# Thirty empty TensorE instructions per layer, so that a layer is a whole number of 256-instruction fetches

## The chip, the cores and the metric

The kernel runs as one program on all eight cores of a Trainium2 chip. The metric is the device time of the slowest core, in microseconds. Each core has a TensorE (matrix multiplication; its weight loads are shown as an engine of their own, PEld), a VectorE (DVE), a ScalarE (ACT), a GpSimd (POOL) and a SyncE (SP), each with its own stream of instructions, held together by semaphores.

## The reference

The program is a sandwich of four parts: a recurrent attention (a delta rule over 16 heads), a stack of six transformer layers with attention in local windows, a linear attention, and a mixture of experts. The change lies in the second part. Each of its six layers computes, in float32:

```python
def attn_layer(x, Wqkv, qs, ksc, Wo):
    q, k, v = (sh(t) for t in jnp.split(x @ Wqkv, 3, -1))   # 16 heads of 64
    q = l2norm(q) * qs
    k = l2norm(k) * ksc
    q = q * cos * scale + rotate_half(q) * sin * scale
    k = k * cos * inv + rotate_half(k) * sin * inv
    out = local_attention(q, k, v)     # windows of 32, each looking at itself and the one before
    return out.transpose(0, 2, 1, 3).reshape(b, n, INNER) @ Wo

def ffn_layer(x, g, bln, W1, b1, W2, b2):
    xn = (x - mu) / jnp.sqrt(var + 1e-05) * g + bln
    a, gate = jnp.split(xn @ W1 + b1, 2, -1)
    return a * jax.nn.gelu(gate, approximate=False) @ W2 + b2
```

with 1,024 tokens of width 128 on a core, in residual form, layer after layer.

## The kernel before, in words

The 1,024 tokens are cut into 8 blocks of 128 (`NJ = 8`), and the six layers run as one line of 48 blocks, s = 0 to 47 (block s belongs to layer s // 8). Each engine works through a list `pair(k)`, written out by hand, that holds two blocks' worth of steps; the blocks in one list differ, so that the stages of several blocks overlap in time (software pipelining), and `for k in PAIRS` emits it without any branch. The order on each engine is thus fixed, and semaphores alone decide when an instruction may go.

On TensorE a pair holds, for each of two blocks: projections of q, k and v in three split products (`project`, line 1307), turns of q and k (`turn_qk`, line 1338), the window scores (`scores`, line 1354: 128 matmuls of 64x32 by 64x64 in one loop, each with its weight load, 256 instructions in a row with no wait between), the turns of the probabilities (`turn_p`, line 1368), the products with the values (`pv`, line 1386), the output projection (`out_proj`, line 1400: `NP = 8` float32 matmuls of 128x128, each in two passes, so 16 loads and 16 matmuls), and the steps of the feed-forward net (`ff_turn`, `ff_back`, `ff_up`, `ff_down`, lines 1411 to 1451). In the list, `scores(2k-3)` stands near the head, `scores(2k-2)` behind `out_proj(2k-4)`, and `out_proj(2k-3)` close to the end; so `scores(s+2)` is the first score loop after `out_proj(s)` for an odd s.

The waits: `take(bank, ...)` (line 1297) waits until the last reader of an accumulator bank is done; `project` (line 1304) and `turn_p` (line 1378) wait for weights and for probabilities, and others stand ahead of the first matmul of a step. A matmul carries one wait itself. Where more are due they become semaphore instructions of their own on TensorE, and the trace files them under the line that issued them, as `PEldq EVENT_SEMAPHORE`. The semaphore `scored` counts finished score loops.

Of the kernel before, what the change touches and what calls it, by code (L numbers as in the profile page):

```python
# [956 lines left out]
def stage_b(nc, sem_of, banks, first, XA, identf, Wqkv, Wo, W1, W2, rot_dram, mask_dram, split, vectors_dram, front, small):  # L957
# [13 lines left out]
    NJ = T // P  # L971
# [3 lines left out]
    NP = H // 2  # L975
# [13 lines left out]
    with ExitStack() as ctx:  # L989
# [59 lines left out]
        scored, masked, max_ready, ps_shifted, sm_shifted, exped, p_summed, rinv_ready, p_normed = (  # L1049
            sem("scored"), sem("masked"), sem("max_ready"), sem("ps_shifted"), sem("sm_shifted"), sem("exped"), sem("p_summed"),  # L1050
            sem("rinv_ready"), sem("p_normed"))
# [238 lines left out]
        def _(pe):  # L1290
            read, begun = {}, set()

            def take(bank, *value):

                key = id(bank)
                if key in read:
                    pe.wait_ge(*read[key])
                read[key] = value
# [73 lines left out]
            def pv(s, h):  # L1372
# [14 lines left out]
                                           start=True, stop=True)  # L1387
                mm.then_inc(pv_mm, 1)

            def out_proj(s):  # L1390

                if not is_block(s):
                    return
                l = s // NJ
                if s % NJ == 0:
                    pe.wait_ge(ff_in[l % 2], 16 * FF_LOADS * (l // 2 + 1))
                pe.wait_ge(ot_copied, 2 * s + 2)
                take(PO[0], attn_added, s + 1)
                for p in range(NP):
                    mm = pe.matmul(PO[0][:, 0:P], wo[:, l % 2, p, :], OT[:, p, :], start=(p == 0), stop=(p == NP - 1))  # L1400
                mm.then_inc(wo_mm, 1)

            def ff_turn(f):
# [50 lines left out]
            def pair(k):  # L1454
# [16 lines left out]
                turn_qk(2 * k - 2, 3)  # L1471
                v_proj(2 * k - 1, 0)
                out_proj(2 * k - 4)
                scores(2 * k - 2)
                qk_proj(2 * k, 0)
# [13 lines left out]
                v_proj(2 * k, 0)  # L1489
                ff_up(k - 3, 2)  # L1490
                out_proj(2 * k - 3)
                qk_proj(2 * k + 1, 0)
                v_proj(2 * k, 1)
# [1291 lines left out]
```

## Time and profile before

| | us |
|---|---|
| median of three runs | 1051.61 |
| the runs | 1051.2, 1051.61, 1119.41 |
| the profiled execution | 1052.02 |
| its span on the slowest core (core 0) | 1050.2 |
| spans of the eight cores | 1047.4 to 1050.2 |
| busy on core 0: VectorE, TensorE, GpSimd, ScalarE | 906.5, 865.0, 828.1, 758.3 |

The span runs from the first to the last instruction; what the execution takes beyond it is start and end. The stack of six layers lies from about 200 to 925 us of the span. Busy time is the sum over instructions that do work; matmuls overlap, and semaphore instructions are not counted. The trace's times of start are on the clock of the span.

### The profile page before, as it was taken

To read this page: it belongs to the slowest core of one execution; us is meant where nothing else is said; L and a number is where in the kernel's file an instruction comes from. 1 tells how busy PE (TensorE), PEld (TensorE's weight loads), DVE (VectorE), ACT (ScalarE), POOL (GpSimd) and SP (SyncE) were. 2 spreads that over 40 slices of the span, in tenths; PEclk is the share of its full clock that TensorE was granted. 3 is DMA by queue.
4 is the path that set the end of the run, shared out by engine and by line. 5 is a ranking of instruction groups with operands and counts; after the bars stand their busy time and mean duration, and the time that the engine had idled before them with its cause. 6 is when DMAs were issued, how large, how long until landed. Compare 5 with 4: busy or idle time off the path is not lost. (4 is left out here: it accounts for less than half of the span.)

```text
span 1050.2 us, 34348 instructions; the slowest of 8 cores (1047.4 to 1050.2 us)
## 1 busy us (share of the span) xinstructions
PE 865.0 (82%) x13247; PEld 734.3 (70%) x13247; DVE 906.5 (86%) x2292; ACT 758.3 (72%) x1631; POOL 828.1 (79%) x819
## 2 busy tenths in 40 slices
PE   3234114799999999999999999999999999867696
PEld 3133012588788878888878888778888788755596
DVE  8997998899899988999999999889999899546534
ACT  4245233788788978988888888788888789755343
POOL 3985769899899998999999999889999899600000
PEclk8558555899999999999999999999999999987799
DMA  3002100061012122111221121121221021003000
GB/s 83 0 1 71 40 8 22 27 170 56 14 58 63 57 67 66 44 44 58 77 76 54 58 72 47 49 63 47 77 77 57 14 68 55 25 11 101 1 1 11
DMA packets 43005, 52.24 MB, mean 50 GB/s; under 512 B 5918, under 2 KB 29276, under 8 KB 42716
## 3 DMA queue, kind: packets, MB, share of 16 engines
q1 hardware_dynamic: 42844, 50.04, 16.4%
q8 instruction: 107, 1.75, 0.7%
q14 instruction: 54, 0.44, 0.1%
HBM read 24.07 MB, written 0.79 MB: 24 GB/s over the span
## 5 line engine op out<-in xcount | busy, mean ns | idle before, releaser
L1189 POOL TENSOR_TENSOR b_qk<-b_qk,b_m 128x512 f32<-128x512 f32 x192 | 245.6, 1285 | 4.5 <-DVE b_m L1800 4.5
L1198 POOL TENSOR_TENSOR b_qk<-b_qk,b_rn 128x512 f32<-128x512 f32 x192 | 199.2, 1050 | 2.6 <-DVE b_rn L1847 2.6
L1809 DVE TENSOR_REDUCE b_ss<-b_sq 128x8 f32<-128x512 f32 x192 | 128.2, 678 | 9.0 <-ACT b_sq L1519 8.3
L1622 ACT COPY b_PTz<-Z 64x512 f32<-64x512 f32 x192 | 111.2, 579 | 21.9 <-PE Z L1368 20.1
L1338 PE MATMUL Z<-zero_ident,b_qk 128*128 128x128 f32 x768 | 117.3, 281 | 1.7 <-issue 0.8
L1338 PEld LDWEIGHTS Z<-zero_ident,b_qk 128*128 128x128 f32 x768 | 94.9, 145 | 24.5 <-POOL b_qk L1198 4.0
L1233 POOL TENSOR_TENSOR b_Sm<-b_Sm,b_rinv 128x512 f32<-128x512 f32 x96 | 100.5, 1047 | 8.3 <-DVE b_rinv L1904 8.2
L1386 PE MATMUL PV_PO<-b_PTz,b_VS 128*64 128x64 f32 x1536 | 96.9, 226 | 1.7 <-ACT b_PTz L1622 1.3
L1400 PEld LDWEIGHTS PV_PO<-b_OT,b_wo 128*128 128x128 f32 x768 | 93.0, 192 | 5.2 <-ACT b_OT L1635 1.2
L1400 PE MATMUL PV_PO<-b_OT,b_wo 128*128 128x128 f32 x768 | 93.7, 275 | 1.4 <-ACT b_OT L1635 1.1
L1386 PE MATMUL PV_PO<-b_PTz,b_V 128*64 128x64 f32 x1536 | 93.5, 222 | 0.0
L1386 PEld LDWEIGHTS PV_PO<-b_PTz,b_VS 128*64 128x64 f32 x1536 | 77.9, 137 | 18.5 <-issue 16.3
L1519 ACT ACTIVATE b_sq<-PT_PQ 128x512 f32<-128x512 f32 x96 | 56.8, 591 | 46.5 <-PE PT_PQ L1307 45.8
L1354 PE MATMUL PT_PS<-b_kT,b_qT 64*32 64x64 f32 x3072 | 73.0, 226 | 8.3 <-issue 8.3
L1386 PEld LDWEIGHTS PV_PO<-b_PTz,b_V 128*64 128x64 f32 x1536 | 78.3, 138 | 0.0
L1354 PE MATMUL Z<-b_kT,b_qT 64*32 64x64 f32 x3072 | 72.1, 225 | 5.8 <-issue 4.4
L1354 PEld LDWEIGHTS Z<-b_kT,b_qT 64*32 64x32 f32 x3072 | 63.3, 105 | 13.8 <-issue 9.6
L1796 DVE TENSOR_TENSOR b_qk<-Z,b_tab 128x512 f32<-128x512 f32 x96 | 64.9, 676 | 7.2 <-ACT b_sq L1519 5.1
L1796 DVE TENSOR_TENSOR b_qk<-PT_PQ,b_tab 128x512 f32<-128x512 f32 x96 | 65.8, 685 | 5.6 <-issue 3.2
L1354 PEld LDWEIGHTS PT_PS<-b_kT,b_qT 64*32 64x32 f32 x3072 | 62.3, 105 | 9.1 <-issue 9.1
L1211 POOL TENSOR_TENSOR b_Sm<-b_Sm,b_mx 128x512 f32<-128x512 f32 x48 | 50.3, 1047 | 22.8 <-DVE b_mx L1877 22.4
L1897 DVE TENSOR_REDUCE b_rs<-b_Sm 128x8 f32<-128x512 f32 x96 | 65.0, 677 | 2.0 <-ACT b_Sm L1611 1.8
(377 smaller groups left out, 2767.4 us busy)
## 6 DMA issues: line engine op xcount, KB each, us to landing
b_VS<-b_V SPq DMA_DIRECT2D x96, 192.0 KB, 2.6
raw<-in_L_ffn_Wqkv_dram SPq DMA_DIRECT2D x48, 192.0 KB, 2.8
b_VS<-b_V SPq DMA_DIRECT2D x96, 64.0 KB, 2.6
b_wo<-in_L_ffn_Wo_dram SPq DMA_DIRECT2D x24, 128.0 KB
b_w<-in_L_ffn_W_dram SPq DMA_DIRECT2D x12, 170.5 KB
a_X<-in_L_attn_x_dram SPq DMA_DIRECT2D x2, 512.0 KB, 4.2
b_rot<-in_rot_dram SPq DMA_DIRECT2D x1, 1024.0 KB, 6.7
raw<-in_L_ffn_W_dram SPq DMA_DIRECT2D x4, 256.0 KB, 2.9
```

Of the source, the lines that this page charges most:

```text
L1189: pool.tensor_tensor(x, x, m2[:, c % 2, :], ALU.add).then_inc(summed, 1)
L1198: pool.tensor_tensor(x, x, rn[:, s % 2, 8 * c:8 * c + 8].unsqueeze(2).broadcast_to([P, 8, DH]), ALU.mult)\
L1233: pool.tensor_tensor(x, x, rinv[:, s % 2, 8 * h:8 * h + 8].unsqueeze(2).broadcast_to([P, 8, HALF]), ALU.mult)\
L1338: mm = pe.transpose(PT[g % 2][:, p * P:(p + 1) * P], qk[:, s % 2, (4 * g + p) * P:(4 * g + p + 1) * P], identf[:, :])
L1354: mm = pe.matmul(PS[a][lo:lo + WIN, P * c + HALF * u:P * c + HALF * u + HALF], qT[r, s % 2, 2 * c + b, WIN * w:WIN * w + WIN], kT[r, 2 * c ...
L1386: mm = pe.matmul(out[:, i], v, PTz[:, a, 2 * h + p // 2, i, p % 2, :, :].rearrange("p u t -> p (u t)"), start=True, stop=True)
L1400: mm = pe.matmul(PO[0][:, 0:P], wo[:, l % 2, p, :], OT[:, p, :], start=(p == 0), stop=(p == NP - 1))
L1519: act.activation(sq[:, c % 2, :], PQ[c % 2][:, :], ACT.Square).then_inc(squared, 1)
L1622: ins = act.copy(PTz[r, h, :, :, :, u, :].rearrange("p c i b t -> p (c i b) t"), PT[h][r, :].rearrange("p (c t) -> p c t", t=WIN))
L1796: dve.tensor_tensor(qk[:, s % 2, c * 512:(c + 1) * 512].rearrange("p (h d) -> p h d", d=DH), src, ctab, ALU.mult)
L1809: dve.tensor_reduce(ss[:, 8 * c:8 * c + 8, 0], sq[:, c % 2, :].rearrange("p (h d) -> p h d", d=DH), AX.X, ALU.add)\
L1897: dve.tensor_reduce(rs[:, 8 * h:8 * h + 8], half_of(s, h), AX.X, ALU.add).then_inc(p_summed, 1)
```

## The change

A helper issues 2n waits for a count that was reached long before, and the output projection of the fourth block of each layer (s % 8 == 3) calls it with n = 5 behind each of its matmuls but the last two; in the first layer behind each but the last. That is six fills of ten waits in layers 1 to 5 and seven in layer 0.

```diff
+            def fill(n):
+
+
+                for _ in range(2 * n):
+                    pe.wait_ge(scored, 1)
+
             def out_proj(s):
 
                 if not is_block(s):
@@
                 take(PO[0], attn_added, s + 1)
                 for p in range(NP):
                     mm = pe.matmul(PO[0][:, 0:P], wo[:, l % 2, p, :], OT[:, p, :], start=(p == 0), stop=(p == NP - 1))
+                    if s % NJ == 3 and p < NP - (2 if s > NJ else 1):
+                        fill(5)
                 mm.then_inc(wo_mm, 1)
```

## Rows read from the trace of the kernel before

**Rows 1.** The DMA queues: packets, MB, share of 16 engines

```profile
q8 instruction: 107, 1.75, 0.7%
```

**Rows 2.** Stretches: length; PE, PEld, DVE, ACT, POOL busy (x); clock, DMA share, GB/s

```profile
350.00:375.00 25.00, 25.00 (x447) 21.73 (x446) 24.30 (x58) 22.14 (x49) 24.86 (x26) 1.00 0.20 60
258.58:380.67 122.09, 119.92 (x2089) 103.23 (x2088) 115.30 (x257) 106.72 (x222) 117.75 (x113) 0.99 0.17 51
```

**Rows 3.** One line's instructions, 258.58 to 380.67 us: ns min/median/max, first, last start

```profile
L1297 PEldq EVENT_SEMAPHORE  x124: 51/51/1022, 259.0 to 379.3; - x124
L1304 PEldq EVENT_SEMAPHORE  x6: 51/51/760, 280.9 to 292.4; - x6
L1378 PEldq EVENT_SEMAPHORE  x16: 51/51/51, 272.1 to 376.5; - x16
```

**Rows 4.** Timeline: weight loads of the output projection, blocks 3, 5, 7

```profile
258.59 1.97 PEld L1400 LDWEIGHTS PV_PO<-b_OT,b_wo 128*128 128x128 f32 x16
292.01 1.97 PEld L1400 LDWEIGHTS PV_PO<-b_OT,b_wo 128*128 128x128 f32 x16
321.57 1.97 PEld L1400 LDWEIGHTS PV_PO<-b_OT,b_wo 128*128 128x128 f32 x16
```

**Rows 5.** Waits of the weight loads, 258.58 to 925 us: total us, times, longest

```profile
PEld Z L1354 <- issue: 9.5, 24, 2.4
PEld PT_PS L1354 <- issue: 9.1, 5, 2.4
```

**Rows 6.** Timeline of TensorE around 268 us: start, length, idle time before

```profile
266.69 0.22 PE L1354 MATMUL Z<-b_kT,b_qT 64*32 64x64 f32 x1
268.87 0.31 PE L1354 MATMUL PT_PS<-b_kT,b_qT 64*32 64x64 f32 x1 [1.97 <-issue]
```

**Rows 7.** Weight loads of line 1354, 265.5 to 267.5 and 387.6 to 389.1 us

```profile
L1354 PEld LDWEIGHTS Z<-b_kT,b_qT x56: 102/106/107, 265.6 to 266.6; 64*32 64x32 f32 x56
L1354 PEld LDWEIGHTS PT_PS<-b_kT,b_qT x54: 102/106/107, 265.6 to 266.6; 64*32 64x32 f32 x54
...
L1354 PEld LDWEIGHTS Z<-b_kT,b_qT x63: 102/106/107, 387.6 to 388.8; 64*32 64x32 f32 x63
L1354 PEld LDWEIGHTS PT_PS<-b_kT,b_qT x62: 102/106/107, 387.7 to 388.8; 64*32 64x32 f32 x62
```

**Rows 8.** DMA: instruction packets starting 262.4 to 266.4, then 266.4 to 266.5 us

```profile
DMA packets 0, 0.00 MB, mean 0 GB/s; under 512 B 0, under 2 KB 0, under 8 KB 0
...
q8 instruction: 1, 0.02, 59.1%
```

**Rows 9.** Stretches behind two gaps, columns as in rows 2

```profile
268.87:272.28 3.41, 3.41 (x29) 2.84 (x30) 2.73 (x5) 1.63 (x4) 2.55 (x3) 0.50 0.00 0
543.40:546.80 3.40, 3.37 (x41) 2.75 (x43) 2.92 (x5) 2.33 (x5) 2.32 (x3) 1.00 0.03 5
```

**Rows 10.** Timeline: loop scores(11) and what follows; a wait at line 1338

```profile
238.04 0.27 PE L1338 MATMUL Z<-zero_ident,b_qk 128*128 128x128 f32 x1
238.66 0.49 PE L1338 MATMUL Z<-zero_ident,b_qk 128*128 128x128 f32 x3 [0.36 <-issue]
...
357.96 0.24 PE L1354 MATMUL Z<-b_kT,b_qT 64*32 64x64 f32 x1
...
360.34 0.59 PEld L1338 LDWEIGHTS Z<-zero_ident,b_qk 128*128 128x128 f32 x4
```

**Rows 11.** Semaphore instructions near 257.2, 264.1, 265.5, 272.1, 272.2 us

```profile
L1297 PEldq EVENT_SEMAPHORE  x1: 51/51/51, 257.2 to 257.2; - x1
L1297 PEldq EVENT_SEMAPHORE  x1: 51/51/51, 264.1 to 264.1; - x1
L1297 PEldq EVENT_SEMAPHORE  x1: 51/51/51, 265.5 to 265.5; - x1
L1378 PEldq EVENT_SEMAPHORE  x1: 51/51/51, 272.1 to 272.1; - x1
L1297 PEldq EVENT_SEMAPHORE  x1: 51/51/51, 272.2 to 272.2; - x1
```

## The prediction

> **What bounds the kernel now.** I read the DMA queues first, because the change speaks of fetches. One queue carries instructions: 107 packets, 1.75 MB [rows 1], so about 16,400 bytes a packet. Then the table by stretch [rows 2]. The change sits in the six-layer attention stage, about 200 to 925 us. In 350 to 375 us TensorE is busy all 25.00 us and GpSimd 24.86: two engines at the bound. Between the output projections of blocks 3 and 11, one layer apart, TensorE is busy 119.92 of 122.09 us.
>
> That same row counts a layer: 2,088 weight loads and 2,089 matmuls, and as each matmul has one weight load, one of the two falls on an edge; with 146 semaphore instructions [rows 3] it is 2 x 2,088 + 146 = 4,322 TensorE instructions. 4,322 = 16 x 256 + 226, and 226 + 30 = 256.
>
> Where do the lost microseconds sit? The starts of the output projection, two blocks apart, give 292.01 - 258.59 = 33.42 us, then 321.57 - 292.01 = 29.56 [rows 4]. So a pair of blocks costs 29.56 us undisturbed, and some pairs cost about 4 more. From block 3 on, eight of the pairs are longer than 30 us; their excess over 29.56 adds up to 24 us (five are 33.4 to 33.9, one 31.7, two 30.4 and 30.3; rows 4 show the first of them and an undisturbed pair). The waits say what they are: 9.5 us in 24 and 9.1 us in 5 waits at the score matmuls of line 1354, the longest 2.4 us, released by "issue", that is by no other engine [rows 5]. The first: 266.69 to 268.87 us, inside one run of 256 score instructions [rows 6]. Of that run 56 + 54 = 110 weight loads came before the gap, of the next layer's gap at 388.8 us 63 + 62 = 125 [rows 7]. Two instructions per load: the gaps stand 220 and 250 instructions into the run, exactly 30 apart. That is what a boundary every 256 instructions does when a layer is 30 short of a multiple. Just before the first gap no instruction packet starts from 262.4 to 266.4 us, and one starts at 266.4 to 266.5 and takes 0.95 us (59.1% of 16 engines in 0.1 us) [rows 8]. TensorE stops at 266.7 because it has used up its instructions, and resumes 268.87 - 267.4 = 1.46 us after the packet ended. After that gap the granted clock is half (0.50, the 1.2 GHz level) for 3.41 us; in the gap at 543.4 us it stays 1.00 [rows 9]. Half speed for 3.41 us is 1.7 us of work. 2.2 + 1.7 = 3.9 is the 33.42 - 29.56.
>
> A rule of the Trainium skill (Runtime: NRT & Kernel Launch, Instruction fetch mechanics) speaks against the change: the sequencer fetches the next 256-instruction page while it executes the current one, so that crossing is mostly hidden. The gap of 2.18 us at a crossing disagrees here; what the rule would make of the change is the last rival below.
>
> **The change part by part.** Removed: the drift. Every boundary from block 3 on falls somewhere else, so I take the whole 24 us out and price the new places.
>
> New places. Counting onwards in program order, the first layer's 35 empties move the boundary from 220 to 185 instructions into the run scores(8l+5), the first after the filled projection, and 30 per layer then hold it there. Two bursts on, one block apart each, the boundaries fall 205 into scores(8l+6), then 127, 147, 71, 91, and 15 into scores(8l+11), 35 into the next. In the trace, runs with the boundary 30 to 186 instructions in lose nothing in themselves (I went through all 46 of them by position); the trouble is at the ends.
>
> (1) scores(8l+11), boundary at 15. The fetch of the block after it can start only once TensorE is past the boundary, and this block is short of time: the run starts at 357.96 us, and the instruction that will then be the next boundary, a weight load of line 1338, runs at 360.34 [rows 10], 2.38 us later. A packet starts about 0.9 us into a run (266.45 - 265.56 [rows 7, 8]), takes 0.95 and needs 1.46 more: 3.3 us. Stall 0.9; the longer packets in the trace would make it 1.4. Nearest case: a boundary 20 into a run stalled line 1338 from 238.04 to 238.66, 0.62 us [rows 10], with five more instructions of room. I take 1.0, five times (blocks 11 to 43): 5.0 us.
>
> (2) scores(8l+5), boundary at 185. This is the uncertain one. The crossing ahead of it now lies in the filled projection, 71 instructions ahead of the run, in code with a semaphore instruction every seven to thirteen. There, the packet before the gap of 268.87 waited 4 us after its crossing at 262.42 and started just when the run did. But that crossing was only 36 instructions ahead. Bounds: no stall, if the packet starts at the crossing or soon after, as it does in most other places; and 2.4 us and the clock, as now. Between them: the packet starts once some 60 instructions have passed, at the semaphore instruction ahead of the last one before the run. Those two stand at 264.1 and 265.5 us [rows 11], 1.38 apart. Then the packet starts about 0.4 us ahead of the run, ends at +0.55, and the block runs at +2.0; TensorE wants it at 185/256 of the run's 1.27 us, +0.92. Stall 1.1 us. A stall of that size, nearer to the 0.62 us row than to 2.18, I expect without a fall of the clock. Six times: 6.6 us.
>
> (3) scores(8l+6) at 205: between 186, where the trace shows no stall, and 240, where cores lose up to 0.6. I take 0.1, six times: 0.6.
>
> (4) The empties themselves. Each fill is ten waits on something long done. The instruction holds two waits and the following matmul takes one, so a fill is five semaphore instructions. Two in a row start at 272.1 and 272.2 us, the records 0.11 us apart, though each is written down as 0.05 [rows 11]. All 185 uncovered: 185 x 0.11 = 20 us; none uncovered: 0, since TensorE's sequencer runs ahead of its array. How far ahead at this place: the semaphore instruction at the head of the projection runs at 257.2 us [rows 11] and the first load at 258.59 [rows 4], 1.42 us. The array takes the 16 loads in 1.97 [rows 4]; the seventh matmul, 12 loads in, starts 1.44 after the first (12/16 of 1.97 would be 1.48). With the fills, each gap is 9 instructions in the sequencer, 5 x 0.11 + about 0.02 = 0.57 us. Six gaps: 3.42 + 0.19 of start, against 1.42 + 1.44 of cover: 0.74 us shows. In the first layer seven gaps, 1.09. Sum 5 x 0.74 + 1.09 = 4.8 us. What hides the rest is the sequencer's lead. GpSimd has 0.14 us of slack in 25 [rows 2], so I count on nothing absorbing this.
>
> Sum: 5.0 + 6.6 + 0.6 + 4.8 = 17.0 put in, 24 taken out: -7.0. The profiled execution took 1052.0 us (span 1050.2), 0.4 above the median of the runs shown, so I forecast 1045.0 for both.
>
> **The rivals.**
> (b) Slower: in (2) the packet starts only with the run, as before the gap of 268.87. All six layers then pay what some pay now, 2.35 + 1.7 = 4.05 us, 24.3 instead of 6.6: 1045.0 + 17.7 = 1062.7. For it: the same code ahead of the same run showed it in two layers [rows 6, 7]. Against it: 71 instructions of distance instead of 36 and 6. It decides from the point where the packet starts later than the run: about 0.9 us after it the stall is over 2 us and the clock falls.
> (c) Prompt fetch at the crossing, no stall in (2): 1045.0 - 6.6 = 1038.4. For it: most crossings in long runs of matmuls are followed by a packet within 1 us. Against: rows 8.
> (d) The fills thin out TensorE's work so that the clock falls, as after a gap [rows 9], in every layer: 6 x 1.7 = 10.2, 1055. Against: the fills leave only some 0.1 us between matmuls, far below the 1.97 us of idleness after which it fell [rows 6].
> (e) The gaps are not of the boundary's making, and stay; then only the fills come: 1052.0 + 4.8 = 1056.8. Against: the step of exactly 30 [rows 7]. This is also what the Trainium skill's rule (Runtime: NRT & Kernel Launch, Instruction fetch mechanics) would give.
>
> **How the numbers follow.** Forecast 0.38, (b) 0.28, (c) 0.20, (d) 0.07, (e) 0.07. Unknowns inside the forecast: the stall of (1) 0 to 1.4 each, and the fill from 0 to, with a sequencer that cannot use its lead, some 10 us: 1036 to 1053 alone. The range takes in (c) and reaches (b): 1035 to 1063. A change of 2%, 21 us, is about what a measurement of this kernel can tell from none. Faster by that needs the 24 us gone at almost no price, 0.05; slower needs (b) together with an uncovered fill, 0.04; the rest, 0.91, within 2%.
>
> **What would show it.** Right: 108 instruction packets; the score waits at line 1354 with no 2-us gap from 350 us on, but six of about 1 us in scores(8l+5), each at the same instruction, with the instruction packet starting just ahead of the run; idle time of 1 us at line 1338 after scores(8l+11), five times; the filled projection 0.7 us longer than 1.97; pairs of 29.6 us elsewhere. (b) shows six gaps of over 2 us with clock 0.50 behind them; (c) none in that run; (d) clock below 1 at the filled projections; (e) gaps at drifting instructions. I am wrong altogether if the long pairs are as many as before, or if gaps come at runs whose boundary lies between 35 and 185.

## The result

The changed kernel takes 1041.34 us (median of six runs, 1040.13 to 1041.64) where the kernel before takes 1052.36: a ratio of 0.9887, with a 95% interval of 0.9877 to 0.9898. Some executions, as the one of 1119.41 us before, show a lower clock on the cores of one die and take longer; the medians in us here are over all executions, the ratios and intervals leave these out. In the profiled executions the span goes from 1050.2 to 1039.7 us.

All of it comes out of the six-layer stack. From the output projection of block 3 to that of block 45 the mean over the eight cores was 642.3 us and is 629.6 (worked out from the starts of that projection on every core): -12.7. The parts ahead of it and behind it take 1.0 and 0.5 us longer in the mean; within one execution they differ between the cores by 2 to 5 us, and no run here separates why.

The instruction queue of the changed kernel, and the waits of its weight loads from 262 to 900 us on its slowest core (core 2; total us, times, longest):

```profile
q8 instruction: 108, 1.77, 0.8%
```

```profile
PEld Z L1338 <- POOL b_qk L1198: 10.7, 16, 1.6
PEld PV_PO L1406 <- issue: 5.0, 19, 0.4
PEld Z L1354 <- issue: 3.5, 21, 0.2
```

Against [rows 5]: the five waits of up to 2.4 us at PT_PS are gone, and what is left at Z is at most 0.2 us each. New are 5.0 us at line 1406, the filled projection (it was line 1400). And a line of 10.7 us appears that blames GpSimd; more on it below.

The clock, by stretch (length; PE, PEld, DVE, ACT, POOL busy; clock, DMA share, GB/s), the changed kernel from block 3 to block 11 and over most of the stack:

```profile
260.90:381.78 120.88, 119.10 (x2089) 102.25 (x2089) 115.16 (x257) 106.78 (x222) 118.82 (x114) 1.00 0.19 54
262.00:925.00 663.00, 645.62 (x11321) 554.61 (x11321) 617.10 (x1404) 577.75 (x1194) 623.18 (x594) 1.00 0.19 56
```

The stretch from block 3 to block 11, one layer long, took 122.09 us before [rows 2] and takes 120.88, with the clock at full speed throughout.

Where are the 30 empties to be seen? In the timeline, the weight loads of the projection of blocks 3 (its first eight loads), 5, 7 and 9, and of block 11 in four rows:

```profile
260.94 1.08 PEld L1406 LDWEIGHTS PV_PO<-b_OT,b_wo 128*128 128x128 f32 x8
...
291.86 1.97 PEld L1406 LDWEIGHTS PV_PO<-b_OT,b_wo 128*128 128x128 f32 x16
321.43 1.97 PEld L1406 LDWEIGHTS PV_PO<-b_OT,b_wo 128*128 128x128 f32 x16
350.97 1.97 PEld L1406 LDWEIGHTS PV_PO<-b_OT,b_wo 128*128 128x128 f32 x16
...
381.80 1.08 PEld L1406 LDWEIGHTS PV_PO<-b_OT,b_wo 128*128 128x128 f32 x8
383.14 0.30 PEld L1406 LDWEIGHTS PV_PO<-b_OT,b_wo 128*128 128x128 f32 x2 [0.26 <-issue]
383.69 0.30 PEld L1406 LDWEIGHTS PV_PO<-b_OT,b_wo 128*128 128x128 f32 x2 [0.25 <-issue]
384.24 0.52 PEld L1406 LDWEIGHTS PV_PO<-b_OT,b_wo 128*128 128x128 f32 x4 [0.25 <-issue]
```

The pair from block 3 takes 291.86 - 260.94 = 30.9 us, then 29.6, 29.5, and the pair that holds scores(11) takes 381.80 - 350.97 = 30.8. Unfilled, the projection loads for 1.97 us; filled, from 381.80 to 384.76, 2.96. The first four matmuls run on the sequencer's lead; then the lead is used up, and each gap of five empties puts 0.25 us of idle time ahead of the next loads, at a period of 0.55.

### The profile page after: what moved, and what is told of

Its sections match the earlier page's. It is cut to its first block and busy times, and to the rows that moved or that the text cites. A ratio compares the mean times of both kernels' runs of the same rounds, so it can differ in the third digit from the quotient of the medians.

```text
span 1039.7 us, 34533 instructions; the slowest of 8 cores (1033.1 to 1039.7 us)
## 1 busy us (share of the span) xinstructions
PE 859.4 (83%) x13247; PEld 728.9 (70%) x13247; DVE 905.1 (87%) x2292; ACT 759.0 (73%) x1631; POOL 827.8 (80%) x819
## 5 line engine op out<-in xcount | busy, mean ns | idle before, releaser
L1338 PE MATMUL Z<-zero_ident,b_qk 128*128 128x128 f32 x768 | 114.4, 277 | 1.3 <-POOL b_qk L1198 0.6
L1338 PEld LDWEIGHTS Z<-zero_ident,b_qk 128*128 128x128 f32 x768 | 92.7, 142 | 29.8 <-POOL b_qk L1198 10.9
L1406 PE MATMUL PV_PO<-b_OT,b_wo 128*128 128x128 f32 x768 | 98.1, 277 | 5.5 <-DMA b_w<-in_L_ffn_W_dram 2.4
L1808 DVE TENSOR_TENSOR b_m<-PT_PQ,b_tab 128x512 f32<-128x512 f32 x96 | 65.4, 681 | 0.0
L1808 DVE TENSOR_TENSOR b_m<-Z,b_tab 128x512 f32<-128x512 f32 x96 | 65.4, 681 | 0.0
```

Source lines behind the costliest of these rows:

```text
L1338: mm = pe.transpose(PT[g % 2][:, p * P:(p + 1) * P], qk[:, s % 2, (4 * g + p) * P:(4 * g + p + 1) * P], identf[:, :])
L1808: dve.tensor_tensor(m2[:, c % 2, :].rearrange("p (h a d) -> p h a d", a=2, d=DH // 2), swapped, stab, ALU.mult)\
```

## The boundary behind scores(11), and a releaser that is not one

The gap of the slowest core behind scores(11), in the timeline of the weight loads, then GpSimd's instructions there, then the instruction queue from 359.16 to 359.20 us:

```profile
359.91 0.19 PEld L1307 LDWEIGHTS PT_PQ<-b_wh,b_xl 128*128 128x128 f32 x1
361.60 0.50 PEld L1338 LDWEIGHTS Z<-zero_ident,b_qk 128*128 128x128 f32 x4 [1.50 <-POOL b_qk L1198]
```

```profile
358.57 3.05 POOL L1198 TENSOR_TENSOR b_qk<-b_qk,b_rn 128x512 f32<-128x512 f32 x3
361.58 1.30 POOL L1189 TENSOR_TENSOR b_qk<-b_qk,b_m 128x512 f32<-128x512 f32 x1
```

```profile
q8 instruction: 1, 0.02, 162.5%
```

The profile puts this wait down to GpSimd, whose third product ends at 361.62. In the kernel before, the same three products stood at nearly the same time:

```profile
358.74 3.07 POOL L1198 TENSOR_TENSOR b_qk<-b_qk,b_rn 128x512 f32<-128x512 f32 x3
```

and there line 1338 ran at 360.34 without a wait [rows 10], 1.5 us ahead of the end of the third: it needs an earlier one. What it waits for now is its instruction. A packet starts at 359.2, takes 1.04 us (162.5% of 16 engines in 0.04 us) and the block runs 1.4 us later. The boundary at 15 instructions into scores(11) is the cause, as the experiments with the boundary at 35 show below: the same gap is gone there.

## The experiments

A crossing is the boundary ahead of a run; its distance in instructions from the run is 256 less the boundary's place in the run. All runs but one put 30 empties into every layer from the second on; they differ in where these stand and in how many the first layer has, which sets the place of the boundary.

**The same empties, another place of the boundary.** The first layer's 35 are left out.

```diff
-                    if s % NJ == 3 and p < NP - (2 if s > NJ else 1):
+                    if s % NJ == 3 and p < NP - (2 if s > NJ else NP):
```

> The 30 empties stay in layers 1 to 5, in the same gaps of the same output projection, and only the first layer's 35 go; so the boundary is held 35 instructions later, 220 into scores(8l+5) instead of 185, 240 into scores(8l+6) and 50 into scores(8l+11). Theory 'place' (only where the boundary falls counts): all six runs scores(8l+5) stop for 2.1 to 2.4 us and lose 1.7 more to the clock, 24 us, some 2 us at scores(8l+6), none at scores(8l+11), five fills at 1.0: about 1059, slower than before, though every layer is a whole number of fetches. Theory 'lead' (the fill uses up the lead of TensorE's sequencer, and a sequencer without lead asks for its next block promptly): only the first layer, which has no fill, stops (4 us), and the sum is about 1039. If the number of fetches in a layer mattered by itself, it would stay near 1041.

Measured: 1045.37 us, ratio 0.9925 (0.9909 to 0.9941). Neither theory held. The first layer, without a fill, stops for 2.2 to 2.5 us on all eight cores. Of the 40 runs scores(8l+5) behind a fill, 11 stop for more than 0.5 us, and 5 of these for 1.9 to 2.2. So empties just ahead of a crossing make the packet earlier (in the median 1.3 us ahead of the run instead of 1.0 behind it), though not always. In the slowest core, scores(47) also got a boundary, at 218, and stopped for 2.4.

**15 in the first layer.**

```diff
-                    if s % NJ == 3 and p < NP - (2 if s > NJ else 1):
+                    if s % NJ == 3 and p < NP - (2 if s > NJ else NP - 3):
```

> First layer 15 empties instead of 35: the boundary is held 205 into scores(8l+5), 225 into scores(8l+6), 35 into scores(8l+11); the crossing ahead of scores(8l+5) is 51 instructions ahead of it instead of 71, just behind the filled projection. The wait of about 1.05 us behind scores(8l+11) should go in either theory (5 us). Theory 'place' with an edge at 60 to 70 instructions of distance: six stops of 4.0 us, about 1059. Theory 'lead': no stop, about 1035 to 1036, with 0.2 us per layer at scores(8l+6).

Measured: 1039.21 us, ratio 0.9856 (0.9833 to 0.9879). No stop at scores(8l+5) on any core, and the pairs that hold scores(8l+11) are back at 29.5 to 29.6 us. In half of the cores scores(47), now with its boundary at 203, stops for 1.9 to 2.8 us; the part behind block 45 takes 150.7 us on these (mean) and 147.7 on the others. The stage from block 3 to 45 is 623.6 us (mean), 6.0 below that of the changed kernel. That is the 5 us behind scores(8l+11), and 20 empties fewer in the first layer.

**The same place, the empties spread.** The projection is as it was before, and the empties stand around it in the hand-written order of the pair, with three = (10, 10, 10), in the first layer (12, 11, 12):

```diff
+                fill(fill_at[0])
                 out_proj(2 * k - 3)
+                fill(fill_at[1])
                 qk_proj(2 * k + 1, 0)
+                fill(fill_at[2])
                 v_proj(2 * k, 1)
```

> The same 30 (first layer 35) empties and the same boundary 185 into scores(8l+5), but not between the projection's matmuls: ten ahead of the projection, ten behind it, ten behind the next q projection, where the sequencer's lead of 1.4 to 1.5 us covers ten empties of 0.106. Theory 'place': the fill's 1.0 us per layer goes, 5.9 us, and no stop comes: about 1035.5, with the 1.05 us behind scores(8l+11) as in the changed kernel. Theory 'lead': with part of the lead kept, the packet ahead of scores(8l+5) starts late again, between 1.1 us (about 1042) and 4 us (about 1059) per layer.

Measured: 1036.4 us, ratio 0.9841 (0.9826 to 0.9855). Most pairs with the empties take 29.8 us instead of 30.5, as the projections of blocks 11 and 13 show (timeline, slowest core):

```profile
380.77 1.97 PEld L1406 LDWEIGHTS PV_PO<-b_OT,b_wo 128*128 128x128 f32 x16
410.82 1.97 PEld L1406 LDWEIGHTS PV_PO<-b_OT,b_wo 128*128 128x128 f32 x16
```

410.82 - 380.77 is 30.05 in this layer of this core, 29.8 in most; the projection is back at 1.97. So thirty empties cost about 0.25 us a layer where the sequencer has a lead each time, and 0.93 where they stand together. No scores(8l+5) stops: 48 of 48. The 1.05 us behind scores(8l+11) stay.

**Both.** Three times five in the first layer, so that the boundary is at 205.

```diff
-                three = (10, 10, 10) if k > 3 else (12, 11, 12)
+                three = (10, 10, 10) if k > 3 else (5, 5, 5)
```

> The empties spread as in the run before, the boundary held at 205 as in the run with 15 empties in the first layer. If neither distance nor lead delays the fetch, all costs go: about 1030. Theory 'place': stops of 4.0 us in six layers without a fill's cost, about 1053. Theory 'lead': the same if the lead is kept, 1053, else 1030.

Measured: 1034.39 us, ratio 0.9812 (0.9792 to 0.9831). In between: 18 of 48 runs scores(8l+5) stop for 0.7 to 1.3 us, most of them in the last two layers, none for 2 us or more, and behind scores(8l+11) at most 0.3 us is left.

**The empties far from the crossing.** One block earlier, some 500 instructions ahead of scores(8l+5).

```diff
-                    if s % NJ == 3 and p < NP - (2 if s > NJ else 1):
+                    if s % NJ == 2 and p < NP - (2 if s > NJ else NP):
```

> The first run with the boundary held at 220 showed its stops halved in the layers that have a fill (0.2 to 2.2 us, most under 0.8, instead of 2.1 to 2.7). Here the 30 empties (none in the first layer) stand one block earlier, in the projection of the third block of a layer, some 500 instructions ahead; scores(8l+5) is held at 220 again, and the code around its crossing is what it was before. Theory 'place and lead' (a crossing 36 instructions ahead of a run is too close unless empties just ahead have taken the sequencer's lead): all six stop for 2.1 to 2.7 us and lose 1.7 to the clock, 24 us, plus 2 us at scores(8l+6) and 5 to 6 for the fills: 1058 to 1061, slower than before. Theory 'empties anywhere' (a whole number of fetches, or empties in general, ease the fetch): as in the first run, about 1045.

Measured: 1065.32 us, ratio 1.0104 (1.0035 to 1.0172): about 1% slower than before, with every layer from the second on a whole number of fetches. All 48 runs scores(8l+5) stop, for 2.18 to 2.75 us. The waits of the weight loads on the slowest core:

```profile
PEld PT_PS L1354 <- issue: 14.2, 6, 2.4
PEld Z L1354 <- issue: 8.8, 28, 2.4
PEld PV_PO L1406 <- issue: 7.0, 26, 0.3
```

The time is above the expectation because the fill itself costs 1.9 us a layer in this place (pairs of 31.47 us), because scores(47) stops as well, and because the kernel before itself measured 1055.0 beside it, 3 us above its first figure; what the stops cost is less than expected (see (b) below).

**The same far empties, boundary at 185.**

```diff
-                    if s % NJ == 3 and p < NP - (2 if s > NJ else 1):
+                    if s % NJ == 2 and p < NP - (2 if s > NJ else 1):
```

> The same far fill with 35 in the first layer: scores(8l+5) at 185, its crossing 71 instructions ahead in code without any empties. If distance decides, no stop in scores(8l+5), and the packet starts 2.5 to 3 us after the crossing, well ahead of the run; the time is that of the changed kernel plus what the boundary at 5 instructions into scores(8l+4) costs, at most 1 us in each of five layers: 1041 to 1047. If empties near the crossing are what made it prompt in the changed kernel, the packet starts 0.4 us ahead of the run or later: stops of 1.1 to 4.0 us in all six, 1048 to 1070.

Measured: 1059.23 us, the median of ten executions, of which seven took 1054.49 to 1062.16 and three 1101 to 1150; ratio 1.002, with a wide interval, 0.9974 to 1.0065: same as before by the interval, and above what was expected. Its point is scores(8l+5). In 43 of 48 runs there is no stop, and the packet starts 6.1 to 7.0 us ahead of the run, that is 0.5 to 1.4 us *before* the array reaches the crossing; the sequencer, which ran 1.4 us ahead of the array near there [rows 4, 11], would pass it about then. In the other five it starts 0.9 us behind the run's start, and these stop for 2.1 to 2.7 us. So with 71 instructions of distance the packet is prompt without any empties near, nearly always. The time went elsewhere: 1.9 us for the far fill, an idle time of 0.9 to 1.5 us at the boundary 5 instructions into scores(8l+4) (cores 0 and 1), which I had put at 1 at most, and the 1.05 behind scores(8l+11). All three lie in one pair, which takes 33.2 us in the mean, 3.6 over.

**The first layer's empties alone.**

```diff
-                    if s % NJ == 3 and p < NP - (2 if s > NJ else 1):
+                    if s == 3 and p < NP - 1:
```

> The first layer's 35 empties alone; the boundary then drifts by 30 a layer as before, from 185 into scores(5) to 215, 245, 19, 49, 79. Theory 'place': stops of about 4 us with the clock where the drift brings a boundary to 196 to 252 of a run scores(odd): scores(13) at 215, scores(21) at 245, scores(31) at 217, scores(39) at 247, so 16 us, 2 us of small ones, a fill of 1.35: about 1048.5 to 1049.5. If the first boundary set the rest, it would be near 1041.

Measured: 1051.34 us, ratio 0.9968 (0.9938 to 0.9998). The stops are back, and where the drift puts them: on core 0 at scores(13) with the boundary at 215, scores(21) at 245, scores(31) at 217 and scores(39) at 247, of 2.4 to 2.7 us each. The waits of the weight loads, slowest core:

```profile
PEld Z L1354 <- issue: 14.3, 25, 2.8
PEld PT_PS L1354 <- issue: 5.8, 3, 2.5
```

By its ratio the time is what the theory 'place' forecast. So it is the constant place that the 30 empties per layer buy, and one good start is not enough.

**A better place.** 25 empties in the first layer, then 20, spread.

```diff
-                three = (10, 10, 10) if k > 3 else (5, 5, 5)
+                three = (10, 10, 10) if k > 3 else (10, 5, 10)
```

> The spread fill (no cost of its own to see, 0.25 us a layer) with 25 empties in the first layer: the boundary at 195 into scores(8l+5) and 25 into scores(8l+11), between the two spread runs measured (185 and 15: 1.05 us a layer behind scores(8l+11); 205 and 35: a late packet at scores(8l+5) in the last layers). By the row of before at 20 to 26 (0.63 to 0.83 behind the run) 0.7 us a layer stays, 3.5 us, and the late packet at scores(8l+5) should go: about 1034, not clearly apart from either.

Measured: 1034.38 us, ratio 0.9805 (0.9726 to 0.9884). No late packet at scores(8l+5) (none over 0.2 us), 0.16 to 0.98 us behind scores(8l+11). Its interval does not tell it from the spread fills at 185 and 205.

```diff
-                three = (10, 10, 10) if k > 3 else (10, 5, 10)
+                three = (10, 10, 10) if k > 3 else (5, 5, 10)
```

> The spread fill with 20 empties in the first layer: 200 into scores(8l+5), 220 into scores(8l+6), 30 into scores(8l+11). Between the spread runs at 195 and 205, both at 1034.4: behind scores(8l+11) about 0.35 us a layer instead of 0.55 to 0.9 and 0.1 to 0.25, and at scores(8l+5) the late packet in some layers, 0 to 1.0. Expected 1033 to 1035; on the same chip as the changed kernel, 7 us (0.7%) below it.

> The changed kernel again, on the same chip as the spread one, for the comparison: 1041.3 as before, 1.1% below the kernel before.

Measured, on one chip and against the same runs of the kernel before: 1031.86 us, ratio 0.9779 (0.9765 to 0.9793), and the changed kernel 1041.59, ratio 0.9875 (0.9856 to 0.9894). The spread fill at 200 beats both, by 2.2% and by 0.9%. The intervals do not meet. The waits on its slowest core have nothing of the fetch left above 0.8 us:

```profile
PEld Z L1354 <- issue: 4.9, 22, 0.4
PEld Z L1338 <- POOL b_qk L1198: 4.7, 17, 0.8
...
PEld Z L1307 <- issue: 1.1, 4, 0.4
```

**All runs together**, the run scores(8l+5) on eight cores (a stop is a gap of over 0.5 us between two instructions at the boundary; worked out from the traces; for the kernel before, the two layers whose boundary lies past 190; for the first experiment, the five layers with a fill):

| empties | boundary at | stops | longest us | packet, median us from the run's start |
|---|---|---|---|---|
| none (before) | 220, 250 | 16 of 16 | 2.73 | +1.0 |
| far | 220 | 48 of 48 | 2.75 | +1.0 |
| in the projection | 220 | 11 of 40 | 2.20 | -1.3 |
| spread | 205 | 18 of 48 | 1.27 | -1.7 |
| in the projection | 205 | 0 of 48 | | -3.4 |
| spread | 200 | 1 of 48 | 0.96 | -2.1 |
| spread | 195 | 0 of 48 | | -2.4 |
| spread | 185 | 0 of 48 | | -3.3 |
| in the projection (changed kernel) | 185 | 0 of 48 | | -3.9 |
| far | 185 | 5 of 48 | 2.68 | -6.8 |

The distance can be read without any empties near, too, in other runs of the kernel before and of the one with the first layer's empties alone. Before, scores(33), with its boundary at 196 (a distance of 60), stops on all eight cores, for 2.3 to 2.6 us, and scores(15), at 192 (64), on one; with the first layer's empties alone, scores(41), at 192, stops on one core and scores(23), at 188 (68), on two.

## Why the prediction was right or wrong

The forecast was 1045.0 us (1035 to 1063), and 1041.3 was measured. The direction and what is removed held; of the terms put in, one was wrong in its mechanism (6.6 us too much) and one in its size (0.8 too little), and the two cancel only in that 0.8. The time alone does not tell the forecast from rival (c), at 1038.4, as it lies about midway; the traces do.

*Removed, 24 us: right.* By the mean over the cores the twenty pairs from block 3 to block 43 took 23.5 us more than 29.56 each. No run from block 3 on stops for 2 us in the changed kernel, the clock no longer falls, and the far fill at 220 brings every stop back without touching anything else near the run. Rival (e), gaps that are not the boundary's, is out: the gaps go where the boundary goes. What the Trainium skill's rule (Runtime: NRT & Kernel Launch, Instruction fetch mechanics), that a crossing is mostly hidden, would give here is out with it; the traces agree with that rule at 185, where nothing is lost in the run, and not at 220, where the run stops for 2.2 to 2.7 us.

*(1) scores(8l+11): right.* Forecast 1.0 us, five times; the pairs that hold it take 30.6 us instead of 29.56, 1.06 each, 5.3 in sum. With the boundary moved to 35 this goes.

*(2) scores(8l+5): wrong.* Forecast a stop of 1.1 us in six layers, 6.6; measured none. The step that failed is "the packet starts once some 60 instructions have passed". In the changed kernel it starts 1.6 us (median) after the crossing, 3.9 us ahead of the run. In block 13's run, on the slowest core, it starts at 385.6 (0.1 us window; 79.7% of 16 engines, so 1.28 us), and the run's 128 weight loads, 64 of each tile, go through in 1.2 us:

```profile
q8 instruction: 1, 0.02, 79.7%
```

```profile
L1354 PEld LDWEIGHTS Z<-b_kT,b_qT x64: 102/106/107, 389.6 to 390.8; 64*32 64x32 f32 x64
...
L1354 PEld LDWEIGHTS PT_PS<-b_kT,b_qT x64: 102/106/107, 389.6 to 390.8; 64*32 64x32 f32 x64
```

So there is no stop, as in rival (c), which had a chance of 0.20 against 0.38; the delay of 1.6 us is longer than the 1 us that it named. I had drawn a delay of 4 us from one crossing [rows 8], 36 instructions ahead of its run, and stretched it to 71. The far fill at 185 shows that this distance is enough in 43 runs of 48 without empties nearby.

*(3) scores(8l+6) at 205: smaller.* Forecast 0.1 each; the mean is below 0.05, with single gaps up to 0.2.

*(4) The empties: mis-sized.* Forecast 0.74 a layer, 4.8 in sum. The pairs of the filled layers take 0.93 more in four of them, 1.37 more in the first, 0.47 in the last: 5.6. The step is "5 x 0.11 + about 0.02, 0.19 of start": a gap takes 0.55 and not 0.57, but the first empty comes 0.50 us behind the head semaphore and not 0.11, because that semaphore instruction and the first loads and matmuls take that long. With it, six gaps end at 0.50 + 6 x 0.55 + 0.08 = 3.9, against 2.86 of cover: 1.0.

In sum 5.3 + 5.6 = 10.9 came back, and 23.5 - 10.9 = 12.6, which is the 12.7 of the stage. The whole shows 11.0; the rest lies in the parts ahead and behind, which the forecast put at nothing.

*(b)* falls for 185. Where it applies, with the boundary at 220 and no empties near, all six layers stop and the kernel is slower than before; but its price of 24.3 us is too high. The six pairs are 21 us longer than undisturbed ones, and the step that is off is the fall of the clock behind every stop: from 262 to 900 us the eight cores show 22 stretches at half clock for 48 stops (33 for 49 in the kernel before). *(d)* falls: the clock of the stage is 1.00.

What stays open is why a packet is sometimes asked for when the sequencer passes the crossing and sometimes only when the next long run begins. Distance and nearby empties both move it, and one boundary place gives both answers on different cores (far, 185: 43 and 5). No run here separates how.

## What to carry to other kernels

When the instruction count of a loop body that was unrolled is not a multiple of the fetch's 256, the boundary wanders through it, and some iterations pay for it while others do not; look for idle time put down to no engine, and count the instructions between two of them. Padding to a multiple does not remove the crossings, it only fixes them: fix them where they are free, since the far padding, with the boundary held at 220, is 1% slower than none. Spread the padding to places where the sequencer is ahead of the array, and compare two or three places of the boundary before settling.

## What the runs showed of the hardware

- Waits that are long satisfied stand two to a semaphore instruction and cost 0.106 us for each instruction when nothing covers them; the profile writes each down as 0.051.
- From the end of an instruction packet to the first instruction of its block 1.2 to 1.7 us went by in every stop of a score run over 0.5 us, on top of 0.9 to 1.6 us for the packet.
- The same 30 empties cost 0.93 us in the projection of a layer's fourth block, 1.9 in that of the third, and about 0.25 spread over three places with a lead.
- Empties just ahead of a crossing bring the packet forward: at 220 from 48 of 48 stops to 11 of 40.
- A gap of 1.5 us that the fetch made was put down by the profile to GpSimd, whose semaphore happened to be the last near it.
